# Gated recurrence with output projection: the last block's output in three pieces

### What is the reference?

```python
x = x + einsum('bsi,io->bso', x * ys[:, None, :], weight) * d[:, None, :]
# ys = cond / sqrt(256);  d = rsqrt(einsum('bi,io->bo', ys * ys, weight * weight) + 1e-8)

def step(H, xs):
    xz, xr, xh = xs                       # X @ Wx.T + bx for each gate
    Z = sigmoid(xz + H @ Whz.T + bhz)
    R = sigmoid(xr + H @ Whr.T + bhr)
    H_tilda = tanh(xh + R * H @ Whh.T + bhh)
    H_new = Z * H + (1.0 - Z) * H_tilda
    return H_new, H_new @ Whq.T + bhq     # Y
x = x + transpose(Ys)
```

### Which lines change?

The output of block 15 is made in three pieces: the columns of steps 0 to 7, of steps 8 to 11 and of steps 12 to 15. The first is computed by `bulk` in steps 8 to 11 of block 15, finished on VectorE in steps 14 and 15, and stored. The second is computed in steps 12 to 15, and finished and stored behind the last step. The third is computed at the end, as 24 bf16 products of 32 columns in place of four f32 products of 128 columns. They are ordered by the part of H that they read. The pieces go to free banks of `chunk_bank` instead of `y_bank`. In the last step's `split_h` the packing copy stands first instead of behind the two levels of rests.

```diff
--- before.py
+++ after.py
@@ -228,6 +228,13 @@
 
             return 1 + KC * max(0, n + 1 - NB // GROUPS)
 
+        LAST = NB - 1
+        LAST_COLS = (slice(0, BC // 2), slice(BC // 2, 3 * BC // 4), slice(3 * BC // 4, BC))
+
+        def last_y(m, seg):
+
+            return chunk_bank[1 - LAST % 2][seg % 2][:, m * BC + LAST_COLS[seg].start:m * BC + LAST_COLS[seg].stop]
+
         def whole_bulk(n, j):
 
             return n == 0 or (n == 1 and j < 4)
@@ -250,11 +257,15 @@
             for q in range(2):
                 sp.sem_inc(stored[q], 16)
 
-            for n in range(NB):
+            for n in range(LAST):
                 sp.wait_ge(res_ready, (n + 1) * KC)
                 sp.dma_start(out[:, :, (n + 1) * BC:(n + 2) * BC], result[:, n % 2, :, :]).then_inc(stored[n % 2], 16)
-            for q in range(2):
-                sp.wait_ge(stored[q], 16 + 16 * (NB // 2))
+            for i, cols in enumerate(LAST_COLS):
+                sp.wait_ge(res_ready, (NB + i) * KC)
+                sp.dma_start(out[:, :, NB * BC + cols.start:NB * BC + cols.stop], result[:, LAST % 2, :, cols]
+                             ).then_inc(stored[LAST % 2], 16)
+            sp.wait_ge(stored[0], 16 + 16 * (NB // 2))
+            sp.wait_ge(stored[1], 16 + 16 * (NB // 2 + len(LAST_COLS) - 1))
 
         @block.gpsimd
         def _(pool):
@@ -337,6 +348,10 @@
 
             def split_h(slot, t1):
 
+                if t1 == T + 1:
+                    for k in range(KC):
+                        dve.wait_ge(h_ready[k], t1)
+                    nc.vector.tensor_copy(h_word(every_chunk, slot), h_scanned(every_chunk, slot)).then_inc(h_packed, 1)
                 for k in range(KC):
                     dve.wait_ge(h_ready[k], t1)
                     nc.vector.tensor_tensor(h_word(k, slot, 1), h_scanned(k, slot), h_scanned_high(k, slot), ALU.subtract
@@ -345,7 +360,8 @@
                     dve.wait_ge(h_rest[k], t1)
                     nc.vector.tensor_tensor(h_word(k, slot, 2), h_word(k, slot, 1), h_parts(k, slot, 1, 2), ALU.subtract
                                             ).then_inc(h_rest2[k], 1)
-                nc.vector.tensor_copy(h_word(every_chunk, slot), h_scanned(every_chunk, slot)).then_inc(h_packed, 1)
+                if t1 <= T:
+                    nc.vector.tensor_copy(h_word(every_chunk, slot), h_scanned(every_chunk, slot)).then_inc(h_packed, 1)
                 nc.vector.tensor_copy(hidden[:, :, slot, 4:4 + PART:3], h_scanned(every_chunk, slot))
 
             nc.vector.memset(zeros[:, :], 0.0).then_inc(zeros_ready, 1)
@@ -474,6 +490,17 @@
                     out=result[:, n % 2, k, :], in0=y_bank[:, k * BC:(k + 1) * BC], scalar=bq[:, k:k + 1],
                     in1=x1[:, k, n * BC:(n + 1) * BC], op0=ALU.add, op1=ALU.add).then_inc(res_ready, 1)
 
+            def finish_last(seg, k):
+
+                if k == 0:
+                    dve.wait_ge(y_ready, NB + seg)
+                    if seg == 0:
+                        dve.wait_ge(stored[LAST % 2], 16 + 16 * (LAST // 2))
+                cols = slice(LAST * BC + LAST_COLS[seg].start, LAST * BC + LAST_COLS[seg].stop)
+                nc.vector.scalar_tensor_tensor(
+                    out=result[:, LAST % 2, k, LAST_COLS[seg]], in0=last_y(k, seg), scalar=bq[:, k:k + 1],
+                    in1=x1[:, k, cols], op0=ALU.add, op1=ALU.add).then_inc(res_ready, 1)
+
             for t in range(T):
                 p, j, n = t // BLOCK % 2, t % BLOCK, t // BLOCK
                 before = (t - 1) % SLOTS
@@ -509,6 +536,8 @@
                     if j == 8:
                         dve.wait_ge(z_ready, n + 1)
                     take_z(1 - p, j - 8)
+                if n == LAST and j in (14, 15):
+                    finish_last(0, j - 14)
                 if n == 0 and j < 4:
                     if j == 0:
                         dve.wait_ge(linp_ready, GROUPS)
@@ -536,8 +565,9 @@
                                                  ).then_inc(h_ready[k], 1)
                 split_h(t % SLOTS, t + 2)
 
-            for k in range(KC):
-                finish(NB - 1, k)
+            for seg in (1, 2):
+                for k in range(KC):
+                    finish_last(seg, k)
 
         @block.tensor
         def _(pe):
@@ -619,6 +649,21 @@
                                               skip_group_check=True)
                     if j == 7 and last:
                         mm.then_inc(z_ready, 1)
+                elif j >= 8:
+                    for i in range(some.start, some.stop):
+                        mm = last_product(j // 4 - 2, m, k, PRODUCTS[i], j % 4 == 0 and i == 0)
+                    if j % 4 == 3 and last:
+                        mm.then_inc(y_ready, 1)
+
+            def last_product(seg, m, k, parts, first=False):
+
+                wp, part = parts
+                cols = LAST_COLS[seg]
+                at = LAST % 2 * BLOCK
+                return nc.tensor.matmul(
+                    last_y(m, seg), W_OUT[wp][:, k, m * P:(m + 1) * P],
+                    h_parts(k, slice(at + cols.start // B, at + cols.stop // B), part, part + 1),
+                    start=first, stop=True, skip_group_check=True)
 
             def rec(cols, gate, m, k, wp, moving, first=False):
 
@@ -730,10 +775,15 @@
                 bulk(n, j, slice(1, len(PRODUCTS)))
 
             pe.wait_ge(h_packed, T + 1)
-            pe.wait_ge(res_ready, KC * (NB - 1))
-            for m in range(KC):
-                for k in range(KC):
-                    mm = out_tile(1, m, k)
+            for part in range(PARTS):
+                for k in range(KC):
+                    if part == 1:
+                        pe.wait_ge(h_rest[k], T + 1)
+                    if part == 2:
+                        pe.wait_ge(h_rest2[k], T + 1)
+                    for m in range(KC):
+                        for wp in range(PARTS - part):
+                            mm = last_product(2, m, k, (wp, part), part + k + m + wp == 0)
             mm.then_inc(y_ready, 1)
 
 
```

### What does the profiler show before the change?

The page is one execution under the profiler, slowest core; times in us unless marked ns, Lnnn a source line. Parts: engine busy times, 40 slices in busy tenths (PEclk is TensorE's granted clock), DMA queues, the critical chain, the costliest instruction groups (busy, mean ns, idle before and its releaser), DMA issues.

```text
span 639.7 us, 39673 instructions
## 1 busy us (share of the span) xinstructions
PE 626.1 (98%) x16826; PEld 567.4 (89%) x16826; DVE 490.9 (77%) x4047; ACT 209.2 (33%) x1607; POOL 4.5 (1%) x11
## 2 busy tenths in 40 slices
PE   8999999999999999999999999999999999999986
PEld 3689999999999999999999999999999999999875
DVE  5788877777877778787777777777787777777775
ACT  3133333333333332333333333333333333333322
POOL 2000000000000000000000000000000000000000
PEclk9955555555555555555555555555555555555555
DMA  7000000000000000000000000000000000000000
GB/s 263 3 4 3 11 6 4 13 4 12 4 5 12 5 12 4 12 5 4 13 4 12 4 13 4 5 12 5 12 5 4 13 4 13 5 12 4 4 12 11
DMA packets 6629, 8.84 MB, mean 14 GB/s; under 512 B 818, under 2 KB 4914, under 8 KB 6452
## 3 DMA queue, kind: packets, MB, share of 16 engines
q1 hardware_dynamic: 5872, 6.03, 2.9%
q10 hardware_dynamic: 580, 0.28, 0.2%
HBM read 4.21 MB, written 2.10 MB: 10 GB/s over the span
## 4 chain that ended last, share of the span: by engine, by line
PE 93%; DVE 4%; ACT 1%; DMA 1%; issue 1%; DVEq 0%
PE chunk_bank L625 53%; PE z_rec_bank L625 13%; PE chunk_bank L617 12%; PE z_bank L617 6%; PE y_bank L602 6%; PE chunk_bank L634 1%; DMA x<-x_cm 1%; PE chunk_bank L554 1%; DVE lin L367 1%; PE y_bank L560 1%; DVE r_hidden L490 1%; DVE hidden L534 1%; DVE r_hidden L494 0%; DVE r_hidden L498 0%; ACT scan_mul L316 0%
## 5 line engine op out<-in xcount | busy, mean ns | idle before, releaser
L625 PE MATMUL chunk_bank<-r_hidden,w_part 128*128 128x8 bf16 x6144 | 206.3, 169 | 0.2
L625 PEld LDWEIGHTS chunk_bank<-r_hidden,w_part 128*128 128x128 bf16 x6144 | 184.8, 105 | 18.3 <-issue 0.6
L625 PEld LDWEIGHTS chunk_bank<-hidden,w_part 128*128 128x128 bf16 x3072 | 102.4, 104 | 36.0 <-DVE hidden L534 7.4
L625 PE MATMUL chunk_bank<-hidden,w_part 128*128 128x8 bf16 x3072 | 125.0, 173 | 6.2 <-DVE hidden L534 6.2
L534 DVE TENSOR_TENSOR_SCAN hidden<-scan_mul,hidden 128x24 f32<-128x24 f32 x512 | 80.5, 199 | 60.6 <-ACT hidden L319 54.3
L316 ACT ACTIVATE scan_mul<-z_pre 128x16 f32<-128x16 f32 x256 | 57.2, 223 | 197.2 <-DVE z_pre L502 197.2
L625 PE MATMUL z_rec_bank<-hidden_parts,w_part 128*128 128x24 bf16 x3072 | 121.5, 181 | 0.1
L625 PE MATMUL chunk_bank<-hidden_parts,w_part 128*128 128x8 bf16 x3072 | 119.2, 168 | 0.0
L314 ACT ACTIVATE r_bank<-chunk_bank 128x8 f32<-128x8 f32 x256 | 41.5, 162 | 212.1 <-PE chunk_bank L625 206.6
L625 PEld LDWEIGHTS z_rec_bank<-hidden_parts,w_part 128*128 128x128 bf16 x3072 | 103.2, 104 | 0.2 <-DVE z_rec_bank L449 0.2
L625 PEld LDWEIGHTS chunk_bank<-hidden_parts,w_part 128*128 128x128 bf16 x3072 | 102.9, 104 | 0.0
(11 more groups left out here) (80 smaller groups left out, 656.8 us busy)
## 6 DMA issues: line engine op xcount, KB each, us to landing
x<-x_cm SPq DMA_DIRECT2D x4, 512.0 KB, 8.1
out_cm<-result SPq DMA_DIRECT2D x16, 128.0 KB, 2.1
w_rec<-w_rec_cm SPq DMA_DIRECT2D x1, 768.0 KB, 8.4
w_in<-w_in_cm SPq DMA_DIRECT2D x1, 768.0 KB, 9.9
w_mod<-w_mod_cm ACTq DMA_DIRECT2D x1, 256.0 KB, 5.5
w_out<-w_out_cm SPq DMA_DIRECT2D x1, 256.0 KB, 10.4
cond<-cond_cm ACTq DMA_DIRECT2D x1, 8.0 KB, 1.7
bias_rows<-gate_bias ACTq DMA_DIRECT2D x1, 4.0 KB
```

Source lines behind the costliest of these rows:

```text
L625: return nc.tensor.matmul(cols, w_part[wp][:, gate, k, m * P:(m + 1) * P], moving, start=first, stop=True, skip_group_check=True)
```

### What were the times without the change?

| what | us |
|---|---|
| median of 3 runs (lowest to highest) | 642.17 (641.68 to 643.65) |
| profiled execution, its own time | 641.54 |
| its span | 639.7 |
| TensorE busy in the span | 626.1 (98%) |
| VectorE busy / ScalarE busy | 490.9 (77%) / 209.2 (33%) |
| last step: end of the scans | 633.87 |
| copy of H into its packed words (L348), in the chain that ended last | 0.18 |
| first end matmul (L560) starts | 634.42 |
| store of block 15 (L255) is issued | 637.17 |

### Did it help?

Run time stayed within half a per cent, down by 0.33%.

| | before | after |
|---|---|---|
| median of 15 runs each, us (lowest to highest) | 642.55 (640.38 to 643.77) | 640.48 (638.68 to 641.98) |
| ratio after / before, 95% interval | | 0.9967 (0.9955 to 0.9978) |
| profiled execution: span, us | 639.75 | 637.77 |
| start of the last scans in it, us | 633.56 | 633.40 |
| the tail, from there to the end of the span, us | 6.19 | 4.37 |

The kernel is faster by 0.33%, about 2.1 us (1.4 to 2.9 by the interval). The forecast was 640.3 us.

The account below looks back on a forecast made before the run. The prediction took the recurrence's chain, not TensorE's throughput, to bound block 15, and the tail, one chain, to set the end. Earlier start 0.3, products 1.2 and finishes 0.25, about 1.8 us off 642.17, made 640.3 us, range 639.2 to 641.9.

Parts of the forecast that it names:

- The added products and the new finishes inside block 15 cost nothing: Inside block 15: 48 new products and the new finish put at cost 0, steps staying 2.37 us from scan to scan.
- the forecast's main rival: Block 15, steps 8 to 15: added products or their wait delay scans 0.3 us each, ending at 642.7 us; slower 0.06.
- The products start 0.3 us earlier: Tail: pack copy (0.18 us) starts when scans end at 633.87, so TensorE starts near 634.12, 0.3 us earlier.
- 24 products of 32 columns take 0.85 us: Tail: from twelve 24-column products in 0.47 us, the end products take about 0.85 us, 1.2 us less.
- No product waits for the rests of H: Tail, end products: the rests are ready in time; no separate size given.
- The finishes save 0.25 us: Tail: the two 32-column finishes cost about 0.35 us, 0.25 us less than the 0.61 us before.
- SyncE's issue of the store before just gets out of the way: Tail: that issue begins near 634.8 and takes 0.53 us; the last store is ready near 635.4.
- The last store is mostly latency: End of tail: 32 KB but as many rows, so 2.53 us from issue to end is kept, at most 0.2 less.
- The forecast's sum: Tail: 0.3 + 1.2 + 0.25, about 1.8 us off 642.17, making 640.3 us.
- a gain above 0.3%: Whole kernel: a time below the bound at 640.24 us, called faster, chance 0.42.
- one within it: Whole kernel: a change within the 0.3% bound, chance 0.52.

### Why was the prediction right, and which of its terms missed?

The kernel went from 642.55 to 640.48 us (ratio 0.9967, interval 0.9955 to 0.9978). The main cause is the stretch of end products, which fell from 2.11 to 0.86 us, 1.25 of the 1.82 us by which the traces shorten the way from the last scans to the end. It takes both halves of the change, fewer columns and bf16 part products in place of f32 ones:

| end products | 128 columns | 32 columns |
|---|---|---|
| 4 f32 products | 2.11 us | 1.95 us |
| 24 bf16 part products | 2.77 us | 0.86 us |

The traces of four kernels that end with the last of these forms, all different elsewhere, have 0.84 us for its 24 products, as the changed kernel has.

Bf16 products on all 128 columns gave a kernel no faster than before (ratio 1.0003, interval 0.9991 to 1.0015). The split with f32 products at the end gave a ratio of 0.9989 (0.9975 to 1.0003), not told apart from no change. The f32 form is bound by weights at 32 columns: its eight loads (two to a product) take 1.78 of the 1.95 us, 0.22 us each, and they take the same with 128 columns. Bf16 products of 128 columns are bound by columns: the stretch's 2.77 us over 24 is 0.115 each, and in a stream one starts each 0.107 us. At 32 columns they start 0.027 us apart (634.42, 634.44, 634.47, 634.50, 634.52, 634.55 in the trace). The Trainium skill, "TensorE: Matmul & The Clock Gate", section "Weight-path perf modes — Fast Weight Load (FWL) and DoubleRow", says that the fast load of a full 128-column weight applies to types other than FP32; the 0.22 us of an f32 load beside products that start every 0.027 us with a bf16 load each agree with it. The same page, section "Back-to-back issue gap", has the columns over 1.2 GHz as the isolated gap between matmuls at the lower clock; the trace, at a granted clock of 0.50, agrees with 0.107 us for 128 columns and 0.027 us for 32. For 8 columns it does not: an estimate from that page would be 8 / 1.2 GHz = 0.007 us, but 24 such products take 0.81 us in the recurrence, and the measurement decides.

Point by point:

- *The added products and the new finishes inside block 15 cost nothing, since the chain of the recurrence sets the pace and not TensorE.* Right. Twelve steps took 28.45 us against 28.44 before, and with 46 of the 48 products left out again 28.45. TensorE waits there for VectorE and ScalarE, and the finish of step 15 uses a gap of VectorE that shrank from 0.36 to 0.17 us. So the forecast's main rival, scans delayed by 0.3 us in each of eight steps, did not occur. The forecast argued from three steps of the kernel before that hold one finish of 0.34 us; they hold two (at 607.05 and 609.41 us), which makes the argument stronger.
- *The products start 0.3 us earlier, as the pack (the copy of H into its packed words) comes first.* Right in kind, 0.21 us in size. The pack copy started 0.41 us after the start of the scans, not at their end (0.32): VectorE first waits for both scans' results.
- *24 products of 32 columns take 0.85 us, by the 24-column products of the step.* Right: 0.86 with the hand-over. The prediction did not ask what f32 would cost at 32 columns. The theory set up afterwards, that the columns alone make the gain, was wrong: f32 at 32 columns took 1.95 us, 1.09 more.
- *No product waits for the rests of H.* Right. With the pack behind the rests (the second and third bf16 parts), where they are surely ready, the products took the same 0.86 us.
- *The finishes save 0.25 us, and SyncE's issue of the store before just gets out of the way.* Right, with 0.20 us. The finishes ended 0.41 us after they began, 0.2 less than before, and the last store was issued 0.03 us later, as in the kernel before. The issue of the second piece's store had ended at 634.77 + 0.53 = 635.30 us, the last began at 635.35.
- *The last store is mostly latency, at most 0.2 us less, and nothing is put into the sum for it.* Right in kind: a quarter of the bytes saved 0.16 us of 2.58. What the forecast did not see is that the last issue, so close behind another one on its queue, lasted 0.62 us in place of 0.53. With the second piece's store on ScalarE's queue the last issue lasted 0.53 us and the tail fell from 4.37 to 4.29 us. With the pack behind the rests the last store came 0.93 and not 0.58 us behind the one before it, its issue lasted 0.53 us, and the tail grew by 0.11 us though the products started 0.21 us later. Why the issue lasts longer stays open. The Trainium skill, "DMA: Bandwidth & Descriptors", section "Issuing engines are not separate DMA queues", says that initiating on several engines saves only the initiating sequencer's time; the run with ScalarE's queue agrees: 0.09 us less of issue, and from its end to the end of the span 1.80 us, as in the changed kernel. With a single store of 128 KB at the end the tail was 4.53 us, so the early stores bring about 0.15 us of the gain.

The forecast's sum was 0.3 + 1.2 + 0.25 = 1.75 us, called 1.8, and the traces have 1.82. That they are this close is partly luck: the start of the products gave 0.09 us less and the finishes 0.05 less, the products gave 0.05 more, and the store gave 0.16 that the sum left at zero. The measured 2.1 us holds 1.82 in its interval of 1.4 to 2.9. The profiled spans differ by 1.98 us; 0.16 of that stands before the added work begins, so it is not the tail's. Which of the two kernels has it by chance was not followed up. The forecast's time is a little luckier still: 642.17 - 1.8 is 640.4 and not 640.3, and the kernel before measured 642.55 us, not 642.17, beside the changed one. It gave 0.42 to a gain above 0.3% and 0.52 to one within it; the measured 0.33% lies just above, with an interval (0.22 to 0.45%) on both sides of that line.

### What carries over to other kernels?

Work left for the end of a serial chain should be as small as possible, and its form chosen anew for that size: six bf16 part products lost to f32 at 128 columns (2.77 against 2.11 us) and won by more than half at 32 (0.86 against 1.95). Engine gaps inside the chain took 48 products and two finishes for nothing. When output is stored in pieces, look at the distance between two issues on one queue near the end: with a store issued 0.58 us ahead of the last one on its queue, the last took 0.09 us longer to issue.

### What did the runs show of the hardware that was not expected?

- An f32 product's two weight loads took 0.22 us each whether 128 or 32 columns moved: 1.78 us for eight in both cases.
- A product of 8 columns in the recurrence is no cheaper in a stream than one of 32. For 8 columns the chunk_bank groups show 24 in 0.81 us, for 32 columns 24 in 0.84 us. So a smaller last piece would probably not have shortened the products further; no run tried one.
- A store issued by SyncE 0.58 us behind another, 0.05 us after that one's issue had ended, showed an issue of 0.62 us in both kernels that do this; 0.93 us or more behind, the last store's issue showed 0.53 us. Distance alone does not explain it: a second piece's store 1.37 us behind the first showed 0.60 us, and the one on ScalarE's queue 0.62 us.
